# Perceiver layer on eight cores: the four rope and norm tables on another queue, their scaling ahead of the first weight piece

## Chip, cores and metric

The kernel runs on the 8 cores of one Trainium2 chip. Each core handles 4 of the 32 batch entries and holds all weights for itself; the cores do not exchange data. A time is the device time in microseconds of the slowest core, so what counts is how late the last core is.

## What is computed

The layer has three parts with a residual after each: cross-attention with rope, a selective scan, and a block of self-attention with a mixture of experts. Only the opening of the first part is touched. Cut to it:

```python
h = layernorm(x)                                  # x: 64 tokens of 256 per batch entry
q = rms_norm((h @ wq).reshape(B, L, 16, 128), q_norm_w)
k = rms_norm((h @ wk).reshape(B, L, 4, 128), k_norm_w)
v = (h @ wv).reshape(B, L, 4, 128)
k_ctx = rms_norm((ctx @ wk_ctx).reshape(B, T, 4, 128), k_norm_w)
v_ctx = (ctx @ wv_ctx).reshape(B, T, 4, 128)
q = q * cos + rotate_half(q) * sin
k = k * cos + rotate_half(k) * sin
... attention over the context's keys and, causally, the own ones; then the output projection
```

The kernel multiplies cos and sin by the norm weights once (and by the attention's scale for q), so that norm weight and rope become one multiplication each.

## The kernel before

**Tokens and weights.** A core's 256 tokens lie in two tiles of 128. All weights are cut into pieces that run through a ring of 12 slots (class `Weights`): `load` (L103) has SP's queue fetch a piece of 512 KB, `round` (L108) has ScalarE write its rounded high part, `rest` (L112) has VectorE (or POOL) write the low part, which is the difference. TensorE multiplies high by high, high by low and low by high (`product`, L123).

**Cross-attention** (`cross_attention`, L284) walks over 8 steps, each one a group of heads and a token tile. Piece 0 holds wq of the first group, piece 1 its wk, wv and the two weights of the context, piece 2 wq of the second group. Each engine runs a program written out by hand, in order; semaphores join them. The opening, ahead of the loop over steps:

- SP (L361 to L375) issues the loads of token tile 0, piece 0, the first half of the context, piece 1, the four tables (cos, sin, and the two norm weights broadcast over 128 partitions; each lands as 64 KB), pieces 2 and 3, token tile 1, the second half of the context, pieces 4 to 11, and then small tables for later stages.
- ScalarE issues the load of the identity (L388), loads its function table, rounds piece 0, writes the high part of x (`x_split`) and of the context (`context_split`), rounds piece 1, and then squares q, the context's keys and k out of PSUM (`project_q`, `project_context`, `project_kv`, by `square`, L397) before it rounds pieces 2 and 3.
- VectorE (L619 to L635) takes the moments of token tile 0, normalises it, writes the low parts of piece 0, of x, of the context and of piece 1, waits for the four tables, scales them with six instructions (L629 to L631), and goes on with the rope of q (`project_q` and `rope`, L523).
- POOL computes the reciprocal roots and issues two small loads (L668, L669), the identity and a mask converted to the matmul's type.
- TensorE turns x (L722) and runs the products for q, for the context and for k and v of step 0 (L126). They write into two PSUM banks in turn, so the kv product needs the bank that q's product filled: it starts when ScalarE and VectorE have read that bank.

The semaphore `tab_in` counts the landings of the four tables, 16 each, whatever queue they come from; `tabs` tells that both scaled sets are written.

Of the kernel before, what the change touches and what calls it, by code (L numbers as in the profile page):

```python
# [18 lines left out]
ALU = mybir.AluOpType  # L19
# [3 lines left out]
P = 128  # L23
# [6 lines left out]
HD = 128  # L30
# [31 lines left out]
class Kit:  # L62
# [5 lines left out]
    def sb(self, name, shape, dt=F32):  # L68
        return self.ctx.enter_context(self.nc.sbuf_tensor(f"{self.tag}_{name}", shape, dt))
# [4 lines left out]
    def sem(self, name):  # L74
        return self.ctx.enter_context(self.nc.semaphore(f"{self.tag}_{name}"))

    def sems(self, name, n=2):
        return [self.sem(f"{name}{j}") for j in range(n)]
# [205 lines left out]
def cross_attention(nc, X, xd, d, w, tables, first):  # L284
# [6 lines left out]
    with ExitStack() as ctx:  # L291
# [3 lines left out]
        cosw, sinw, normw = ([sb(f"{n}{j}", [P, HD]) for j in range(2)] for n in ("cosw", "sinw", "normw"))  # L295
        cos, sin = sb("cos", [P, HD]), sb("sin", [P, HD])
# [23 lines left out]
        x_in, ctx_in, tab_in, tabs, mask_in = sems("x_in"), sems("ctx_in"), sem("tab_in"), sem("tabs"), sem("mask_in")  # L320
# [39 lines left out]
        @block.sync  # L360
        def _(sp):  # L361
            x_src = xd.rearrange("(t p) n -> p t n", p=P)
            sp.dma_start(X[:, 0, :], x_src[:, 0, :]).then_inc(x_in[0], 16)
            w.load(sp, 0)
            sp.dma_start(ctx_raw[:, :, CT_TILE[0]], d["ctxT"][:, :, CT_TILE[0]]).then_inc(ctx_in[0], 16)
            w.load(sp, 1)
            for dst, src in ((cos, d["cos"]), (sin, d["sin"]), (normw[0], d["qnorm"].partition_broadcast(P)),
                             (normw[1], d["knorm"].partition_broadcast(P))):
                sp.dma_start(dst[:, :], src).then_inc(tab_in, 16)
            for j in range(2, 4):  # L370
                w.load(sp, j)
            sp.dma_start(X[:, 1, :], x_src[:, 1, :]).then_inc(x_in[1], 16)
            sp.dma_start(ctx_raw[:, :, CT_TILE[1]], d["ctxT"][:, :, CT_TILE[1]]).then_inc(ctx_in[1], 16)
            for j in range(4, SLOTS):
                w.load(sp, j)  # L375
            load_tables(sp, tables, d)
            for j in range(SLOTS, 2 * SLOTS - 1):
                name, g = XA_PIECES[j - SLOTS]
                if name == "o":
                    sp.wait_ge(wo_done, XA_LAST[g] + 1)  # L380
                else:
                    bank, before = j_use[name, XA_LAST[g]]
                    sp.wait_ge(J_full[bank], before + 1)
                w.load(sp, j)

        @block.scalar
        def _(act):
            act.dma_start(ident[:], d["ident"]).then_inc(tables["ident_in"], 16)  # L388
            act.preload_act_table_set("natural_log_exp_and_others")

            def x_split(t):
# [107 lines left out]
        def _(dve):  # L499
# [4 lines left out]
            def moments(t):  # L504
                dve.wait_ge(x_in[t], 16)
                dve.bn_stats(stats[:, t, :], X[:, t, :]).then_inc(stat_full, 1)
                dve.wait_ge(stat_full, t + 1)
                dve.memset(scrap[:, t:t + 1], 0.0)
                dve.bn_aggr(mv[:, t, :], stats[:, t, :]).then_inc(mv_full, 1)

            def normalise_tokens(t):
                dve.wait_ge(rstd_full, t + 1)
                dve.tensor_scalar(xn[:, t, :], X[:, t, :], mv[:, t, 0:1], rstd[:, t:t + 1], ALU.subtract, ALU.mult).then_inc(xn_full, 1)

            def x_split(t):
                bank, n = j_use["x", t]
                dve.wait_ge(J_act[bank], n + 1)
                dve.tensor_tensor(XT[:, LO, :, t * P:(t + 1) * P], J[bank][:, 0:DIM].rearrange("p (c n) -> p c n", c=KD),  # L518
                                  XT[:, HI, :, t * P:(t + 1) * P], ALU.subtract).then_inc(J_dve[bank], 1)

            half = HD // 2
# [97 lines left out]
            clear_other_batch()  # L619
            moments(0)  # L620
            normalise_tokens(0)
            w.rest(dve, 0)
            x_split(0)
            context_split(0)
            w.rest(dve, 1)
            dve.wait_ge(tab_in, 4 * 16)

            for j, scale in enumerate((HD ** -0.5, 1.0)):
                dve.scalar_tensor_tensor(cosw[j][:], cos[:], scale, normw[j][:], ALU.mult, ALU.mult)  # L629
                dve.scalar_tensor_tensor(sinw[j][:, :half], sin[:, :half], scale, normw[j][:, half:], ALU.mult, ALU.mult)  # L630
                dve.scalar_tensor_tensor(sinw[j][:, half:], sin[:, half:], scale, normw[j][:, :half], ALU.mult, ALU.mult).then_inc(tabs, 1)  # L631
            dve.wait_ge(tabs, 2)
            project_q(0)
            project_context(0)
# [224 lines left out]
def load_tables(sp, tables, d):  # L859

    for name, src in (("w_x", d["xproj"].rearrange("(k p) n -> p k n", p=P)), ("w_dt", d["dtproj"]), ("dt_bias", d["dtbias"]),
                      ("alog", d["alog"].rearrange("(k p) n -> p k n", p=P)), ("skip", d["skip"]),
                      ("ln1", d["ln1"]), ("ln2", d["ln2"]),
                      ("wr", d["wr"].rearrange("(k p) n -> p k n", p=P))):
        sp.dma_start(tables[name][:], src).then_inc(tables["plain_in"], 16)
# [852 lines left out]
```

## Time and profile before

| | us |
|---|---|
| median of 3 runs | 315.12 (313.81 to 315.62) |
| the profiled execution | 314.69 |
| its span, slowest core (core 2) | 312.9 |
| spans of the 8 cores | 308.1 to 312.9 |
| busy: TensorE / VectorE / ScalarE / POOL | 265.2 / 193.7 / 175.3 / 166.5 |

The span runs from a core's first instruction to its last; the time of an execution is somewhat longer than its slowest span. Busy times are those of core 2 and say little here, as the change touches only the first 20 us; the rows below are taken from there.

### The profile page before, as it was taken

What the parts mean: (1) busy time and instruction counts of PE and PEld (TensorE: products, weight loads), DVE (VectorE), ACT (ScalarE), POOL (GpSimd) and SP (SyncE); (2) the same over time, 40 slices, a digit from 0 to 9 for tenths busy, and PEclk for the clock granted to TensorE, in tenths of its full rate; (3) what the DMA queues carried; (4) which work ended last, traced back from release to release, by engine and by line L of the source; (5) the groups of instructions that cost most, each with busy time, mean ns of one, the idle gap of its engine ahead of it and who ended that gap; (6) DMA issues with size and microseconds to landing.
All of it is one profiled execution on the core that took longest, in us unless ns stands there. A gap on an engine that the chain in (4) does not pass through costs nothing. (4 is left out here: it accounts for less than half of the span.)

```text
span 312.9 us, 5574 instructions; the slowest of 8 cores (308.1 to 312.9 us)
## 1 busy us (share of the span) xinstructions
PE 265.2 (85%) x1922; PEld 243.1 (78%) x1922; DVE 193.7 (62%) x429; ACT 175.3 (56%) x542; POOL 166.5 (53%) x186
## 2 busy tenths in 40 slices
PE   4639797989999696776876899999998699999995
PEld 4429686878888585564655799999998699999994
DVE  2567767767767537997996444444445345767672
ACT  2363967867867675855520255555555256666631
POOL 3077676977876531456553057777665205443432
PEclk9756999999999899695557999999999999999999
DMA  6997452341233012000000020333333406654001
GB/s 155 269 319 256 81 168 69 108 154 62 68 134 104 32 69 69 1 2 0 0 0 2 0 69 2 137 117 103 101 101 103 153 0 161 194 160 145 2 0 36
DMA packets 11708, 28.98 MB, mean 93 GB/s; under 512 B 2368, under 2 KB 4672, under 8 KB 11456
## 3 DMA queue, kind: packets, MB, share of 16 engines
q1 hardware_dynamic: 10848, 26.16, 26.6%
q0 software_dynamic: 688, 2.39, 3.1%
q8 instruction: 16, 0.26, 0.4%
q14 instruction: 12, 0.10, 0.1%
q10 hardware_dynamic: 144, 0.07, 0.1%
HBM read 29.13 MB, written 0.26 MB: 94 GB/s over the span
## 5 line engine op out<-in xcount | busy, mean ns | idle before, releaser
L110 ACT ACTIVATE w_high<-w_raw 128x1024 fp32r<-128x1024 f32 (+1 forms) x53 | 50.2, 951 | 6.3 <-DMA w_raw<-w_attn_dram 6.3
L115 POOL TENSOR_TENSOR w_low<-w_raw,w_high 128x1024 fp32r<-128x1024 f32 (+1 forms) x22 | 49.1, 2232 | 7.6 <-ACT w_high L110 6.7
L115 DVE TENSOR_TENSOR w_low<-w_raw,w_high 128x768 fp32r<-128x768 f32 (+1 forms) x31 | 38.8, 1255 | 7.4 <-ACT w_high L110 7.4
L1546 POOL TENSOR_TENSOR me_HH<-me_hw,me_HH 128x256 fp32r<-128x256 f32 x25 | 22.2, 886 | 37.8 <-ACT me_HH L1448 37.7
L126 PE MATMUL xa_J<-w_high,xa_XT 128*128 128x512 f32 (+1 forms) x64 | 21.7, 390 | 7.6 <-DVE w_low L115 2.9
L126 PE MATMUL sa_J<-sa_HT,w_high 128*128 128x256 f32 x128 | 24.9, 292 | 0.9 <-DVE sa_HT L1241 0.9
L1285 POOL TENSOR_TENSOR sa_PR<-sa_PR,sa_rinv 128x256 f32<-128x256 f32 x16 | 9.8, 615 | 27.6 <-DVE sa_rinv L1218 27.6
L947 ACT ACTIVATE ss_decay<-si_dt,A 128x126 f32<-128x126 f32 x64 | 19.6, 391 | 7.5 <-POOL si_dt L263 4.7
L1069 PE MATMUL ss_Y<-ident,ss_cs 128*128 128x128 f32 x64 | 17.2, 425 | 7.2 <-POOL ss_cs L1036 7.2
L1036 POOL TENSOR_TENSOR ss_cs<-ss_cy 128x256 f32<-128x256 f32 x14 | 14.4, 1030 | 16.2 <-DVE ss_cy L983 16.2
L996 DVE TENSOR_TENSOR_SCAN ss_state<-ss_decay,ss_bx 128x512 f32<-128x512 f32 x16 | 21.7, 1354 | 2.1 <-POOL ss_bx L1025 2.1
L126 PE MATMUL me_ACC<-w_high,me_HH 128*128 128x256 f32 x100 | 22.4, 287 | 0.2
L1069 PEld LDWEIGHTS ss_Y<-ident,ss_cs 128*128 128x128 f32 x64 | 13.5, 300 | 10.1 <-POOL ss_cs L1036 10.0
L1448 ACT ACTIVATE me_HH<-me_hw 128x256 fp32r<-128x256 f32 x25 | 10.5, 419 | 18.7 <-DVE me_hw L1513 18.3
L126 PEld LDWEIGHTS sa_J<-sa_HT,w_high 128*128 128x128 f32 x128 | 19.8, 191 | 1.1 <-DVE sa_HT L1241 1.1
L126 PEld LDWEIGHTS xa_J<-w_high,xa_XT 128*128 128x128 f32 x64 | 12.5, 205 | 9.9 <-DVE xa_XT L518 3.2
L1175 ACT ACTIVATE sa_PR<-sa_S,sa_nmax 128x128 f32<-128x128 f32 x32 | 11.5, 365 | 14.1 <-DVE sa_nmax L1213 14.1
L126 PE MATMUL me_G<-me_HT,w_high 128*128 128x256 f32 x100 | 19.0, 284 | 0.4 <-issue 0.4
L398 ACT ACTIVATE xa_sq<-xa_J 128x128 f32<-128x128 f32 x56 | 14.8, 294 | 7.6 <-DVE xa_t L529 5.1
L126 PE MATMUL me_U<-me_HT,w_high 128*128 128x256 f32 x100 | 18.9, 282 | 0.0
L1513 DVE TENSOR_TENSOR me_hw<-me_C,me_hu 128x256 f32<-128x256 f32 x22 | 9.3, 425 | 15.1 <-PE me_C L1575 15.0
L126 PE MATMUL sa_J<-sa_HT,w_low 128*128 128x256 f32 x64 | 18.2, 284 | 0.0
(240 smaller groups left out, 879.7 us busy)
## 6 DMA issues: line engine op xcount, KB each, us to landing
w_raw<-w_attn_dram SPq DMA_DIRECT2D x28, 512.0 KB, 4.5
w_raw<-w_moe_dram SPq DMA_DIRECT2D x25, 384.0 KB, 3.5
sel_e<-sel_e_dram POOLq DMA_DIRECT2D x1, 1408.0 KB, 6.4
sel_bc<-sel_bc_dram POOLq DMA_DIRECT2D x1, 768.0 KB, 9.2
xa_ctx_raw<-ctxT_dram SPq DMA_DIRECT2D x2, 256.0 KB, 9.6
X<-x_dram SPq DMA_DIRECT2D x2, 128.0 KB, 6.9
out_dram<-X SPq DMA_DIRECT2D x1, 256.0 KB, 2.2
w_x<-xproj_dram SPq DMA_DIRECT2D x1, 160.0 KB, 12.6
```

Source lines behind the costliest of these rows:

```text
L110: act.activation(self.part(HI, j), self.raw(j), ACT.Copy).then_inc(self.rounded, 1)
L115: engine.tensor_tensor(self.part(LO, j), self.raw(j), self.part(HI, j), ALU.subtract).then_inc(self.ready(j)[0], 1)
L126: last = pe.matmul(out, lhs(a), rhs(b), start=start and (a, b) == THREE[0], stop=stop and (a, b) == THREE[-1], **kw)
L398: return act.activation(sq[:, head, :], src, ACT.Square, scale=HD ** -0.5, accum_out=ss[s % 2][:, head, :])
L947: last = act.activation(decay[q % DECAY_RING][:, m, :, 1:], inputs[t].dt[:, half, :].rearrange("p (b l) -> p b l", l=LEN)[:, :, 1:], ACT.E ...
L996: dve.tensor_tensor_scan(state[q % RING][:].rearrange("p m t -> p (m t)"), decay[q % DECAY_RING][:].rearrange("p m b l -> p (m b l)"), bx[ ...
L1036: pool.tensor_tensor(cs[q % RING][:], cy[q % RING][:, 0:2, :], cy[q % RING][:, 2:4, :], ALU.add).then_inc(cs_full, 1)
L1069: mm = pe.matmul(Y[:, t, half, :], cs[q % RING][:, m, :], ident[:], start=False, stop=q % PER_HALF == PER_HALF - 1 and m == 1, skip_group_ ...
L1175: last = act.activation(PR[h % 2][:, t, :], S[h % 2][:, t * P:(t + 1) * P], ACT.Exp, bias=nmax[h % 2][:, t:t + 1], accum_out=rsum[h % 2][: ...
L1285: pool.tensor_tensor(PR[h % 2][:], PR[h % 2][:], rinv[h % 2][:, :, None].broadcast_to([P, NT, P]), ALU.mult).then_inc(pr_full, 1)
L1448: act.activation(HH[i % 2][:, HI], hw[i % 2][:], ACT.Copy).then_inc(hh_hi, 1)
L1546: pool.tensor_tensor(HH[i % 2][:, LO], hw[i % 2][:], HH[i % 2][:, HI], ALU.subtract).then_inc(hh_full, 1)
```

## The change

The four loads move from SP's program to ScalarE's, right behind the identity's load and ahead of the load of the function table. VectorE's wait for them and its six scaling instructions move from behind the low part of piece 1 to a place ahead of the low part of piece 0. Sizes, buffers and counts of the semaphores stay.

```diff
@@ SP
             w.load(sp, 1)
-            for dst, src in ((cos, d["cos"]), (sin, d["sin"]), (normw[0], d["qnorm"].partition_broadcast(P)),
-                             (normw[1], d["knorm"].partition_broadcast(P))):
-                sp.dma_start(dst[:, :], src).then_inc(tab_in, 16)
             for j in range(2, 4):
@@ ScalarE
             act.dma_start(ident[:], d["ident"]).then_inc(tables["ident_in"], 16)
+            for dst, src in ((cos, d["cos"]), (sin, d["sin"]), (normw[0], d["qnorm"].partition_broadcast(P)),
+                             (normw[1], d["knorm"].partition_broadcast(P))):
+                act.dma_start(dst[:, :], src).then_inc(tab_in, 16)
             act.preload_act_table_set("natural_log_exp_and_others")
@@ VectorE
             normalise_tokens(0)
+            dve.wait_ge(tab_in, 4 * 16)
+            for j, scale in enumerate((HD ** -0.5, 1.0)):
+                dve.scalar_tensor_tensor(cosw[j][:], cos[:], scale, normw[j][:], ALU.mult, ALU.mult)
+                dve.scalar_tensor_tensor(sinw[j][:, :half], sin[:, :half], scale, normw[j][:, half:], ALU.mult, ALU.mult)
+                dve.scalar_tensor_tensor(sinw[j][:, half:], sin[:, half:], scale, normw[j][:, :half], ALU.mult, ALU.mult).then_inc(tabs, 1)
             w.rest(dve, 0)
             x_split(0)
             context_split(0)
             w.rest(dve, 1)
-            dve.wait_ge(tab_in, 4 * 16)
-
-            for j, scale in enumerate((HD ** -0.5, 1.0)):
-                ...
             dve.wait_ge(tabs, 2)
             project_q(0)
```

## Rows read from the trace of the kernel before

**Rows 1.** Cores: span from first to last instruction, mean granted TensorE clock

```profile
core 2: 312.9 us, clock 0.911
core 3: 308.1 us, clock 0.937
```

**Rows 2.** Chain of waits, first piece, cores 2 and 3: start us, us, what

```profile
245.69 0.92 ACT me_sqs L1427 x4
...
240.92 0.92 ACT me_sqs L1427 x4
```

**Rows 3.** Timeline, core 2: start us, us, engine line op out<-in [idle before <-releaser]

```profile
5.23 0.41 DVE L513 TENSOR_SCALAR xa_xn<-X,xa_mv,xa_rstd 128x256 f32<-128x256 f32 x1 [1.01 <-POOL xa_rstd L665]
...
7.52 1.06 ACT L110 ACTIVATE w_high<-w_raw 128x1024 fp32r<-128x1024 f32 x1 [5.06 <-DMA w_raw<-w_attn_dram]
...
8.61 1.23 DVE L115 TENSOR_TENSOR w_low<-w_raw,w_high 128x1024 fp32r<-128x1024 f32 x1 [2.97 <-ACT w_high L110]
...
10.60 1.06 ACT L110 ACTIVATE w_high<-w_raw 128x1024 fp32r<-128x1024 f32 x1 [1.23 <-DMA w_raw<-w_attn_dram]
...
11.50 0.63 PE L126 MATMUL xa_J<-w_high,xa_XT 128*128 128x512 f32 x1
11.70 1.23 DVE L115 TENSOR_TENSOR w_low<-w_raw,w_high 128x1024 fp32r<-128x1024 f32 x1 [0.93 <-ACT w_high L110]
...
14.31 0.29 DVE L629 SCALAR_TENSOR_TENSOR xa_cosw<-xa_cos,xa_normw 128x128 f32<-128x128 f32 x1 [1.39 <-DMA xa_normw<-knorm_dram]
...
15.38 0.69 DVE L526 TENSOR_TENSOR xa_t<-xa_J,xa_cosw 128x512 f32<-128x512 f32 x1
...
15.66 0.41 PE L126 MATMUL xa_J<-w_high,xa_CT 128*128 128x256 f32 x1
...
16.32 0.42 DVE L529 TENSOR_TENSOR xa_t<-xa_J,xa_sinw 128x256 f32<-128x256 f32 x1
...
16.77 0.28 ACT L398 ACTIVATE xa_sq<-xa_J 128x128 f32<-128x128 f32 x1 [5.10 <-DVE xa_t L529]
...
17.97 0.58 PE L126 MATMUL xa_J<-w_high,xa_XT 128*128 128x256 f32 x1 [1.89 <-ACT xa_sq L398]
```

**Rows 4.** Timeline, core 3 (first two) and core 5 (last)

```profile
12.10 0.29 DVE L629 SCALAR_TENSOR_TENSOR xa_cosw<-xa_cos,xa_normw 128x128 f32<-128x128 f32 x1
...
13.17 0.69 DVE L526 TENSOR_TENSOR xa_t<-xa_J,xa_cosw 128x512 f32<-128x512 f32 x1
...
14.58 0.29 DVE L629 SCALAR_TENSOR_TENSOR xa_cosw<-xa_cos,xa_normw 128x128 f32<-128x128 f32 x1 [1.96 <-DMA xa_normw<-knorm_dram]
```

**Rows 5.** Windows of 1 us, core 2: engines busy; last: granted clock, DMA share, GB/s

```profile
4.00:5.00 1.00, 1.00 (x6) 1.00 (x6) 0.18 (x2) 0.00 (x0) 0.56 (x2) 1.00 0.10 37
...
10.00:11.00 1.00, 0.78 (x3) 0.67 (x4) 0.77 (x2) 0.40 (x1) 0.00 (x0) 1.00 1.04 255
...
14.00:15.00 1.00, 1.00 (x6) 1.00 (x6) 0.69 (x5) 0.00 (x0) 0.00 (x0) 0.50 1.10 339
```

**Rows 6.** Timeline, core 2, DMA issues and the table load, 0 to 6 us

```profile
0.75 0.40 ACTq L388 DMA_DIRECT2D ident<-ident_dram  x1
1.18 1.28 ACT L389 ACT_TABLE_LOAD   x1 [1.18 <-PEq L1712]
2.98 0.43 SPq L369 DMA_DIRECT2D xa_cos<-cos_dram  x1
...
5.12 0.61 SPq L369 DMA_DIRECT2D xa_normw<-knorm_dram  x1
```

**Rows 7.** Page, costliest groups: xcount | busy us, mean ns | idle before, what ended it

```profile
L110 ACT ACTIVATE w_high<-w_raw 128x1024 fp32r<-128x1024 f32 (+1 forms) x53 | 50.2, 951 | 6.3 <-DMA w_raw<-w_attn_dram 6.3
```

**Rows 8.** DMA issues, core 2, to 60 us: KB each, us to landing

```profile
ident<-ident_dram ACTq DMA_DIRECT2D x1, 64.0 KB, 3.0
...
xa_normw<-knorm_dram SPq DMA_DIRECT2D x1, 64.0 KB, 9.2
...
xmask_r<-xmask_dram POOLq DMA_DIRECT2D x1, 32.0 KB, 10.5
```

More of the change, by code:

```diff
@@ L621, in _ @@
             normalise_tokens(0)
[L622 to L625, printed above, removed]
             dve.wait_ge(tab_in, 4 * 16)
@@ L631, in _ @@
                 dve.scalar_tensor_tensor(sinw[j][:, half:], sin[:, half:], scale, normw[j][:, :half], ALU.mult, ALU.mult).then_inc(tabs, 1)
+            w.rest(dve, 0)
+            x_split(0)
+            context_split(0)
+            w.rest(dve, 1)
             dve.wait_ge(tabs, 2)
```

## The prediction

> **What bounds the kernel now.** I read the cores first [rows 1]. They end between 308.1 and 312.9 us, and the slowest, core 2, sets the time: span 312.9 in an execution that took 314.69, so 1.79 us lie around the span. Then the chain of waits [rows 2]. Its first piece starts at 245.69 us on core 2 and at 240.92 on core 3; behind it comes one row of TensorE work, which the change does not touch. The change acts in the first 20 us, so the question is whether a gain there is carried to 245 us. The cores answer it. The first rope multiplication starts at 15.38 us on core 2 and at 13.17 on core 3 [rows 3, 4], 2.21 apart; at the head of the chain they are 4.77 apart. So the lead of core 3 was not eaten by a later wait but has grown, and its mean granted clock is the higher one (0.937 against 0.911) [rows 1]. I take it that a shift of the opening goes through one to one.
>
> Then the opening on core 2, in order of time [rows 3]. VectorE has nothing to do from 5.64 (5.23 + 0.41) to 8.61, because ScalarE, which rounds piece 0 ahead of it, itself waits 5.06 us for that piece to land. Then come the low parts of pieces 0 and 1, the second one ending at 12.93 (11.70 + 1.23). The product for q has been finished since 12.13. VectorE now waits 1.39 us more, for the last table, and scales from 14.31 to 15.38: six instructions, 1.07 us. Only then does the rope start. On core 5 this wait is 1.96; on core 3 the row of the scaling has no wait at all, because its table had landed [rows 4].
>
> **What the change removes, adds and moves.** Removed from between the second low part and the rope: the wait (1.39 us on core 2, 1.96 on core 5, nothing on core 3) and the scaling (1.07 on all). If the tables have landed by the time VectorE is through with the first normalisation, the same 1.07 us fall into its idle stretch of 2.97 us and cost nothing; that cover is used up if the tables land after 7.54 (8.61 - 1.07).
>
> What is late next, on core 2: the rope can start at 12.95 instead of 15.38, a shift of 2.43. It takes 1.36 us to its last part's end (16.74), ScalarE's squares of q begin right behind it (16.77), and kv starts when they are done, 1.20 after they began (17.97). The product for the context is independent of all this; it runs to 16.07 (15.66 + 0.41), with the clock at 0.50, the 1.2 GHz level [rows 3, 5]. Before, the kv product waited behind it until 17.97 for those squares, as its row says. After, they are done at about 15.5 (12.95 + 1.36 + 1.20), and TensorE is what is late: kv starts at 16.07. The gain at that point is 17.97 - 16.07 = 1.90, not 2.43. From kv on, the order is the old one (square and rope of k, pieces 2 and 3), so 1.90 is what goes into the rest. Core 5 has more to lose and gains more, core 3 has only the 1.07; so core 2 stays the slowest by this sum.
>
> The four DMAs. On SP four issues go (2.98 to 5.73 on core 2) [rows 6], so pieces 2 and 3 are issued up to 2.8 us sooner. I cost that at nothing: all 53 roundings together waited 6.3 us for a landing [rows 7], which is pieces 0 and 1 alone (5.06 + 1.23) [rows 3]. On ScalarE's queue they come behind the identity table's issue (0.75 to 1.15). One issue is 0.43 to 0.61 in the rows, so they end between 2.9 and 3.6 us; its function table load of 1.28 us then ends by about 4.9 instead of 2.46. ScalarE's first work starts at 7.52, so this too is hidden; without that cover it would be 2.4 us. POOL's queue keeps its order.
>
> What no row shows is how fast four small tables land on ScalarE's queue while SP's pours pieces 0 and 1 through the same engines. The bounds: 3.0 us from issue to landing, the identity table on that very queue before the rush; 9.2, the last table in SP's queue; 10.5, a small table on POOL's queue in the rush [rows 8]. Issued at about 2.7, the last table then lands between 5.7 and 13.2 us. I take the end near the identity table, some 4 us, landing at 6.7 to 7.5, since it is the same queue and size, and since the DMA engines moved only 37 GB/s from 4 to 5 us against 339 later [rows 5]: there is a hole that the tables can use.
>
> The other price is on the weights. The tables are 256 KB; ahead of piece 1 they could hold it up by 256/255 = 1.0 us at the rate of 10 to 11 us [rows 5], or not at all if they fit into the hole. Piece 1 landing (10.60 on core 2) decides when the rope starts: each microsecond costs one. I take 0.3, since most of the tables should be through before piece 0 ends.
>
> Sum on core 2: -1.90 + 0.3 = -1.6. From 314.69 that is 313.1. The median of the runs shown is 315.12, 0.43 above the profiled execution; as the next median may lie at either, I say 313.2.
>
> **A rule against it.** In SP's queue the last table needs 9.2 us, the identity on ScalarE's only 3.0 [rows 8], which reads as if the queue made the difference. The Trainium skill, "DMA: Bandwidth & Descriptors", section "Issuing engines are not separate DMA queues", says that loads from all issuing engines interleave on the same DMA engines, and that another issuer saves only issue time. By that rule the tables land with the weights beside them, and the sum would be the second rival's. The rows do not decide it: the identity load ran before the rush.
>
> **Rivals.** *The tables land in the middle.* If the last one lands at T after 7.54, VectorE scales at T + 1.07, and the first low part, x's low part and the q product follow (8.61 to 12.13 in [rows 3], 3.52 us): the rope starts at T + 4.6. That overtakes 12.95 from T = 8.4 and loses everything at T = 10.8. For T = 9.5 the rope starts at 14.1, and the time is about 314.69 - 1.0 = 313.7, from 313.2 to 314.7.
>
> *The early wait becomes the bound.* From T = 10.8 the kernel is slower than before: the first weight piece, whose product needs no table, is queued behind VectorE's wait, and with it TensorE and, through x's low part, ScalarE and POOL. At the far bound, T = 13.2, the rope starts at 17.8, 2.4 later than now: 317.1. For it speaks POOL's 10.5 us [rows 8]; if each DMA engine serves the two queues in turn, the tables end about when piece 1 does, at 10.6. Against it: all tables are issued by 3.6 us, ahead of most of the weight traffic, and POOL's table was issued only in the thick of it, on a queue of another kind. Time: 314.5 to 317.1, say 315.5. A longer idle stretch of TensorE in front of the q product could add to it, as the clock stood at 0.50 at 14 us already [rows 5].
>
> *Little of it arrives.* Core 3 did not wait for the tables at all [rows 4]. If the slowest core of an execution is one like this, or the clock of another stretch sets who is slowest, only the scaling counts: 314.69 - 1.07 + 0.3 = 313.9, within 313.6 to 315.
>
> **How the numbers follow.** First case 0.45, own range 312.2 to 314.0 (2.43 gained and no delay of the weights; 1.0 lost to them). Middle 0.20. Early wait 0.22. Little 0.13. About 0.5% (1.6 us) is what a measurement of this kernel can tell from no change; that puts the bound at 313.55 against the median. Faster by more: three quarters of the first case (0.34), a fifth of the middle (0.04), a quarter of the last (0.03): 0.41. Slower by more (over 316.7 by the median, or over 316.3 by the profiled execution): most of the early wait once the clock's part is added, 0.16. Within: 0.43. The range from 312.0 to 316.4 takes in all but the ends of the first and third case.
>
> **What would show it.** Right: the six scaling instructions sit between 5.6 and 8.6 us; the first low part has only ScalarE as its releaser; the rope follows the low part of piece 1 with no gap; on cores at the 0.50 clock kv follows the context product directly; the head of the chain starts near 244 us. The first step falls if VectorE's scaling is released by a table's DMA after 7.5 us, and the forecast falls with it if that is after 8.4. The weights' step falls if ScalarE's rounding of piece 1 starts more than half a microsecond later than 10.6. The one-to-one step falls if the rope starts 2 us sooner and the chain's head does not.

## The result, and the profile after

The changed kernel takes 319.35 us (median of 4 runs, 318.58 to 319.9) against 314.98 for the kernel before beside it: a ratio of 1.0147, 95% interval 1.0123 to 1.0171, or 4.4 us more. The profiled execution took 318.58, and its slowest core is core 6. First the cores (span, mean granted clock), of which core 3 is the first to end, and the first piece of the chain of waits on core 6 (start, length, what); they answer [rows 1] and [rows 2].

```profile
core 3: 314.0 us, clock 0.916
...
core 6: 317.0 us, clock 0.900
```

```profile
249.61 0.92 ACT me_sqs L1426 x4
```

Now the opening on core 6, from the timeline (start, length, engine, line, what; in brackets the idle time before it and what ended it). Behind the edit most lines of the file have moved by one to five numbers: the scaling's first instruction is L624 now. These rows answer [rows 3] and [rows 6].

```profile
2.63 0.45 ACTq L388 DMA_DIRECT2D xa_normw<-knorm_dram  x1
3.11 1.28 ACT L389 ACT_TABLE_LOAD   x1 [3.11 <-issue]
...
6.25 1.06 ACT L110 ACTIVATE w_high<-w_raw 128x1024 fp32r<-128x1024 f32 x1 [1.85 <-DMA w_raw<-w_attn_dram]
...
12.56 1.06 ACT L110 ACTIVATE w_high<-w_raw 128x1024 fp32r<-128x1024 f32 x1 [1.05 <-DMA w_raw<-w_attn_dram]
14.40 0.29 DVE L624 SCALAR_TENSOR_TENSOR xa_cosw<-xa_cos,xa_normw 128x128 f32<-128x128 f32 x1 [8.56 <-DMA xa_normw<-knorm_dram]
...
15.36 1.22 DVE L115 TENSOR_TENSOR w_low<-w_raw,w_high 128x1024 fp32r<-128x1024 f32 x1
...
16.96 0.80 PE L126 MATMUL xa_J<-w_high,xa_XT 128*128 128x512 f32 x1 [8.65 <-DVE xa_XT L518]
...
19.26 0.63 PE L126 MATMUL xa_J<-w_high,xa_XT 128*128 128x512 f32 x1
...
20.01 0.69 DVE L526 TENSOR_TENSOR xa_t<-xa_J,xa_cosw 128x512 f32<-128x512 f32 x1 [1.36 <-PE xa_J L126]
...
24.00 0.29 DVE L526 TENSOR_TENSOR xa_t<-xa_J,xa_cosw 128x128 f32<-128x128 f32 x1 [0.22 <-ACT xa_sq L398]
```

ScalarE has rounded piece 0 by 7.31 (6.25 + 1.06), but its low part stands behind VectorE's wait for the tables, which lasts 8.56 us and ends at 14.40 with the landing of the last table. The low part of x follows the one of piece 0 on VectorE, and TensorE, which waits for it, is idle for 8.65 us. The old wait of 1.39 us has been exchanged for one six times as long, with everything behind it. Rope to rope, q's has gone from 15.38 [rows 3] to 20.01, and the head of the chain from 245.69 [rows 2] to 249.61. In the product for q the granted clock reads 0.50 (third number from the end; core 6, 18 to 19 us):

```profile
18.00:19.00 1.00, 1.00 (x4) 0.81 (x3) 0.64 (x1) 0.00 (x0) 0.00 (x0) 0.50 1.00 369
```

The DMA issues on core 6 (KB each, us from issue to landing) answer [rows 8]: each table takes longer than the one before it, the last nearly four times the identity's 3.0.

```profile
xa_cos<-cos_dram ACTq DMA_DIRECT2D x1, 64.0 KB, 4.7
xa_sin<-sin_dram ACTq DMA_DIRECT2D x1, 64.0 KB, 5.0
xa_normw<-qnorm_dram ACTq DMA_DIRECT2D x1, 64.0 KB, 8.1
xa_normw<-knorm_dram ACTq DMA_DIRECT2D x1, 64.0 KB, 11.8
```

On core 3, where the tables came soonest, the same order shows, with piece 1 rounded from 10.57 and the scaling from 11.18; over the eight cores the scaling starts at 11.2 to 15.0 us, 0.4 to 1.8 us after the rounding of piece 1 on the same core.

```profile
10.57 1.06 ACT L110 ACTIVATE w_high<-w_raw 128x1024 fp32r<-128x1024 f32 x1 [1.32 <-DMA w_raw<-w_attn_dram]
11.18 0.29 DVE L624 SCALAR_TENSOR_TENSOR xa_cosw<-xa_cos,xa_normw 128x128 f32<-128x128 f32 x1 [5.91 <-DMA xa_normw<-knorm_dram]
...
16.78 0.69 DVE L526 TENSOR_TENSOR xa_t<-xa_J,xa_cosw 128x512 f32<-128x512 f32 x1 [1.36 <-PE xa_J L126]
```

### The profile page after: what moved, and what is told of

Read it like the earlier page. It is cut to its first block and busy times, and to the rows that moved or that the text cites. A ratio compares the mean times of both kernels' runs of the same rounds, so it can differ in the third digit from the quotient of the medians.

```text
span 317.0 us, 5574 instructions; the slowest of 8 cores (314.0 to 317.0 us)
## 1 busy us (share of the span) xinstructions
PE 265.8 (84%) x1922; PEld 244.3 (77%) x1922; DVE 193.7 (61%) x429; ACT 174.9 (55%) x542; POOL 166.2 (52%) x186
## 5 line engine op out<-in xcount | busy, mean ns | idle before, releaser
L126 PEld LDWEIGHTS xa_J<-w_high,xa_XT 128*128 128x128 f32 x64 | 12.6, 205 | 15.6 <-DVE xa_XT L518 10.0
L1068 PEld LDWEIGHTS ss_Y<-ident,ss_cs 128*128 128x128 f32 x64 | 13.5, 299 | 10.4 <-POOL ss_cs L1035 10.2
L685 POOL TENSOR_TENSOR xa_t<-xa_t 128x512 f32<-128x512 f32 x8 | 10.6, 1326 | 17.7 <-DVE xa_t L529 17.6
L1174 ACT ACTIVATE sa_PR<-sa_S,sa_nmax 128x128 f32<-128x128 f32 x32 | 11.5, 363 | 14.1 <-DVE sa_nmax L1212 14.1
```

The costliest lines, as they stand in the source:

```text
L126: last = pe.matmul(out, lhs(a), rhs(b), start=start and (a, b) == THREE[0], stop=stop and (a, b) == THREE[-1], **kw)
L685: pool.tensor_tensor(t1[s % 2][:, 0:4, :], t1[s % 2][:, 0:4, :], t2[s % 2][:, 0:4, :], ALU.add).then_inc(t_sum, 1)
L1068: mm = pe.matmul(Y[:, t, half, :], cs[q % RING][:, m, :], ident[:], start=False, stop=q % PER_HALF == PER_HALF - 1 and m == 1, skip_group_ ...
L1174: last = act.activation(PR[h % 2][:, t, :], S[h % 2][:, t * P:(t + 1) * P], ACT.Exp, bias=nmax[h % 2][:, t:t + 1], accum_out=rsum[h % 2][: ...
```

## The experiments

The theory behind the first four: each DMA engine serves ScalarE's and SP's queue in turn, row by row. Ahead of the end of piece 1 SP has 512 rows in flight (piece 0 and piece 1 with 128 rows of 4 KB each, the context with 256 of 1 KB); the tables are 512 rows of 512 B. Taken in turn, one for one, both lists would end together.

**The order alone.**

```diff
 (changed kernel, on SP)
             w.load(sp, 1)
+            for dst, src in (cos, sin, both norm weights): sp.dma_start(...)
 (on ScalarE)
-            for dst, src in (cos, sin, both norm weights): act.dma_start(...)
```

> Half of the change alone: the scaling and its wait stand ahead of the low part of weight piece 0, the four tables stay on SP's queue behind piece 1. Theory (turns: the DMA engines serve ScalarE's and SP's queue packet by packet in turn, so the tables land about with piece 1 on either queue, and the early wait then holds everything): the last table lands at 10.8 to 14.6 us as in the kernel before, the rope starts 5.6 us later, at 16.4 to 20.2, and the time is 318 to 319.5, nearly the whole loss. Rival (the loss comes from ScalarE's queue, through weights that land later): piece 1 lands at 10 to 10.6 and the time is 315 to 316.

Measured: 1.0097 (1.0069 to 1.0125), 317.59 us. On the slowest core, core 2:

```profile
9.90 1.06 ACT L110 ACTIVATE w_high<-w_raw 128x1024 fp32r<-128x1024 f32 x1 [0.63 <-DMA w_raw<-w_attn_dram]
...
13.00 0.29 DVE L624 SCALAR_TENSOR_TENSOR xa_cosw<-xa_cos,xa_normw 128x128 f32<-128x128 f32 x1 [7.48 <-DMA xa_normw<-knorm_dram]
...
18.60 0.69 DVE L526 TENSOR_TENSOR xa_t<-xa_J,xa_cosw 128x512 f32<-128x512 f32 x1 [1.36 <-PE xa_J L126]
```

Piece 1 is on time (rounded from 8.5 to 10.3 us over the cores, 9.8 to 10.6 before), and the rope is 5.6 us behind the landing, as expected. The early wait makes about two thirds of the loss, a little less than the theory's 318 to 319.5.

**The queue alone.**

```diff
 (changed kernel, on VectorE)
             normalise_tokens(0)
-            dve.wait_ge(tab_in, 4 * 16)
-            ... the six scaling instructions
             ...
             w.rest(dve, 1)
+            dve.wait_ge(tab_in, 4 * 16)
+            ... the six scaling instructions
```

> The other half alone: the tables on ScalarE's queue, wait and scaling at their old place behind the low part of piece 1. Theory: the last table lands at 11 to 15 us, piece 1 at 10.6 to 13.9, the rope starts at the later of the table and piece 1 + 2.35, and 1.07 after that: 14 to 17.3 against 13.1 to 15.7 before; time 315 to 316.5. Rival (ScalarE's queue is the cause): 318 to 319.5 like the whole change. Rival (the queue is better and only the order is bad): below 314.5.

Measured: 1.0043 (1.0018 to 1.0069). The slowest core, core 5:

```profile
13.65 1.06 ACT L110 ACTIVATE w_high<-w_raw 128x1024 fp32r<-128x1024 f32 x1 [3.03 <-DMA w_raw<-w_attn_dram]
...
15.88 0.28 DVE L628 SCALAR_TENSOR_TENSOR xa_cosw<-xa_cos,xa_normw 128x128 f32<-128x128 f32 x1
16.94 0.69 DVE L526 TENSOR_TENSOR xa_t<-xa_J,xa_cosw 128x512 f32<-128x512 f32 x1
```

Here the scaling waits for no table; it follows the low part of piece 1, and that piece is rounded from 13.65 where it was 10.60 [rows 3]. Over the cores this rounding starts at 10.3 to 13.8. So the queue, with the broadcast loads on it, has a price of its own, the weights' delay. The two halves, 0.97 and 0.43%, add up to about the whole 1.47%.

**Half the rows.**

```diff
 (changed kernel, on ScalarE)
-            four loads of 128 rows of 512 B
+            for dst, src in ((rope_in, d["rope"]), (norm_in, d["norms"].partition_broadcast(P))):
+                act.dma_start(dst[:, :], src).then_inc(tab_in, 16)     # rows of 1 KB
```

> The changed kernel with the same 256 KB in half the packets: cos and sin side by side in one table, both norm weights in one vector, so two loads of 1 KB rows on ScalarE's queue in place of four of 512 B. Theory (turns by packet): 16 packets per DMA engine in place of 32, so the last table lands beside the first half of the context, at 7.5 to 9.5 us in place of 11.2 to 15.0; the rope starts at 13 to 15, and the time is 313 to 315.5. Rival (turns by bytes, or the engines simply too full): the landing stays at 11 to 15 and the time at 318 to 319.5.

Measured: 1.0015 (0.9993 to 1.0037). Most of the loss is gone, but the scaling starts only at 9.6 to 11.7 us, later than expected, and piece 1 is rounded from 12.7 to 13.8. The windows of 1 us on core 2 (last: granted clock, DMA share, GB/s) show why turns alone don't explain it:

```profile
7.00:8.00 1.00, 1.00 (x8) 0.92 (x6) 0.00 (x0) 0.61 (x1) 0.00 (x0) 1.00 1.67 36
8.00:9.00 1.00, 0.12 (x2) 0.00 (x0) 0.00 (x0) 0.71 (x2) 0.00 (x0) 1.00 0.20 14
```

With weights queued, the engines moved 36 and 14 GB/s: something stood. It is not this core alone: over the eight cores the two windows read 17 to 176 and 14 to 138 GB/s.

**Tables first, in SP's own queue.**

```diff
 (changed kernel, on SP; ScalarE's four loads go)
             sp.dma_start(X[:, 0, :], x_src[:, 0, :]).then_inc(x_in[0], 16)
+            for dst, src in (cos, sin, both norm weights): sp.dma_start(...)
             w.load(sp, 0)
```

> The early scaling of the changed kernel, but the four loads on SP's queue directly behind token tile 0 and ahead of weight piece 0, where nothing can take turns with them. Theory: in one queue each engine works in order, so the tables land by 5 to 6.5 us and the scaling hides in VectorE's idle stretch; piece 0 and piece 1 land up to 1 us later (piece 1 at 11 to 11.6), the rope starts at 13.3 to 14, and the time is 313 to 314. Rival (early small loads hold up the weights by more than their share): piece 1 at 12 or later, time 315 to 316.

Measured: 1.0041 (1.0015 to 1.0066), the rival's figure and a miss of the theory: piece 1 is rounded from 12.2 to 14.9 us, the scaling starts at 6.9 to 9.6. The issues of core 4 point at the two norm weights, which are read by a broadcast, 128 times from one row in DRAM:

```profile
xa_cos<-cos_dram SPq DMA_DIRECT2D x1, 64.0 KB, 2.3
xa_sin<-sin_dram SPq DMA_DIRECT2D x1, 64.0 KB, 2.7
xa_normw<-qnorm_dram SPq DMA_DIRECT2D x1, 64.0 KB, 4.5
xa_normw<-knorm_dram SPq DMA_DIRECT2D x1, 64.0 KB, 7.0
```

That gave a second theory, one line: reads of the same row wait for one another. The next four runs replace the row by 128 equal ones in DRAM, with everything else as it was.

```diff
-  (normw[0], d["qnorm"].partition_broadcast(P)), (normw[1], d["knorm"].partition_broadcast(P))
+  (normw[0], d["qnorm"]), (normw[1], d["knorm"])      # in DRAM: the vector 128 times
```

**The changed kernel with own rows.**

> The changed kernel with one difference in the data's layout: the two norm weights stand in DRAM as 128 equal rows, as cos and sin have rows of their own, so that no load reads one 512 B line 128 times. Loads, packets, bytes and queues stay. New theory (one line: the 128 packets that all read the same 512 B wait for one another in memory and hold up what shares the DMA engines): both norm tables land within about 1 us of each other, the last by 7 to 9 us in place of 11.2 to 15.0, piece 1 by 10 to 11.5; the rope starts at 12.8 to 14.5, and the time is 312.5 to 314.5. First theory (turns by packet between the two queues): the landing stays with piece 1, at 10.5 to 15, and the time at 317 to 319.5.

Measured: 1.0119 (1.0074 to 1.0164). The one line was not the main cause: the scaling starts at 11.1 to 13.6 us, and on core 6

```profile
11.17 1.06 ACT L110 ACTIVATE w_high<-w_raw 128x1024 fp32r<-128x1024 f32 x1 [0.96 <-DMA w_raw<-w_attn_dram]
12.21 0.29 DVE L624 SCALAR_TENSOR_TENSOR xa_cosw<-xa_cos,xa_normw 128x128 f32<-128x128 f32 x1 [6.33 <-DMA xa_normw<-knorm_dram]
```

the last table again lands about with piece 1. What own rows take off is the late end (15.0 becomes 13.6; piece 1 is rounded from 10.6 to 13.1, where it was 13.9).

**Two wide loads with own rows.**

> Two loads of 1 KB rows on ScalarE's queue, early scaling, and the norm weights as 128 rows. One line: both land by 6 to 8.5 us, the gap of the DMA engines between 7 and 9 us (in which they moved next to nothing) is gone, piece 1 lands by 10 to 11.5 in place of 12.7 to 13.8, rope at 12.5 to 14, time 312 to 313.5. Turns: as with the own rows of 512 B, only earlier; no change against the two wide loads, 315.

Measured: 0.9989 (0.9962 to 1.0015), no difference from the kernel before; the scaling starts at 7.0 to 8.6 us. Piece 1 is rounded from 9.8 to 12.6, in part later than expected. On core 3 the issue of the norm weights, the high part of the context, and the same two windows as above:

```profile
xa_norm_in<-norms_dram ACTq DMA_DIRECT2D x1, 128.0 KB, 6.9
```

```profile
10.56 0.63 ACT L443 ACTIVATE xa_CT<-xa_ctx_raw 128x512 fp32r<-128x512 f32 x1 [1.62 <-DMA xa_ctx_raw<-ctxT_dram]
```

```profile
7.00:8.00 1.00, 1.00 (x7) 1.00 (x5) 0.00 (x0) 0.39 (x1) 0.00 (x0) 1.00 1.09 239
8.00:9.00 1.00, 0.36 (x2) 0.07 (x1) 0.43 (x3) 0.94 (x2) 0.00 (x0) 1.00 0.84 258
```

Over the eight cores the windows now read 235 to 352 and 217 to 322 GB/s. Between this run and the one with own rows of 512 B the bytes and the queue are equal, the rows and the loads half as many, and the last landing moves from 11.1 to 13.6 down to 7.0 to 8.6, 4.5 us on the mean. One of these 4.5 is the earlier issue (1.66 for 2.62 us). That wider rows are simply quicker is no explanation for the rest: on SP's queue alone, in the last two runs below, two wide loads land 1.1 us sooner than four, and are issued 0.9 to 1.8 us sooner. What is left fits turns, and turns by rows better than by whole loads: taken load by load, the second wide load would land with the context, but it is there at 8.57 and the context at 10.56. Whether a turn is one row or a few is not shown. Between this run and the first with two wide loads only the source of the norm weights differs, and the standstill is gone: that is the broadcast. Both are there.

**Tables first with own rows.**

> Tables first in SP's queue with the early scaling, and the norm weights as 128 rows. One line: the four tables land by 4.5 to 5.5 us (cos and sin did by 4.5, the norm weights took until 6.9 to 9.6), piece 0 by 6.5 to 8.5, piece 1 by 10 to 11.5, the rope starts at 12.5 to 14, time 312 to 313.5. If small packets as such hold up the weights: piece 1 stays at 12 to 15 and the time at 315.

Measured: 1.0001 (0.997 to 1.0033). The tables land early, the scaling starts at 5.9 to 6.5, with 3.3 us for the last load on core 6 where it had been 7.0 on core 4 above (3.3 to 3.9 over the cores, for 4.3 to 7.0):

```profile
xa_normw<-knorm_dram SPq DMA_DIRECT2D x1, 64.0 KB, 3.3
```

But piece 1 is rounded from 11.5 to 12.4, not 10 to 11.5, and nothing is won. On core 6 one step of the prediction is seen that the changed kernel, with its late rope, did not reach: with the clock at 0.50 in the context product (14 to 17 us), the kv product follows it directly (16.55, then 16.76), and k's rope follows q's by 4.96 us (13.72 to 18.68), where on core 2 before it was 4.67 (15.38 [rows 3] to 20.05).

```profile
16.55 0.41 PE L126 MATMUL xa_J<-w_high,xa_CT 128*128 128x256 f32 x1
16.76 0.41 PE L126 MATMUL xa_J<-w_high,xa_XT 128*128 128x256 f32 x1
```

**The kernel before with own rows.**

> The kernel before with the norm weights as 128 rows in DRAM and nothing else. One line: the last table lands within 1 us of the third, at 10.5 to 11.5 on all cores (now 10.8 to 14.6), pieces 2 and 3 come up to 2.5 us sooner, no core waits for tables behind the low part of piece 1, the rope starts at 13 to 13.8, and the time is 312 to 313.5. Turns: in one queue nothing takes turns, so no difference, 314 to 315.

Measured: 0.9963 (0.9944 to 0.9982). On its slowest core, core 1, the scaling has no wait left, nor on any other:

```profile
12.88 0.28 DVE L629 SCALAR_TENSOR_TENSOR xa_cosw<-xa_cos,xa_normw 128x128 f32<-128x128 f32 x1
...
13.94 0.69 DVE L526 TENSOR_TENSOR xa_t<-xa_J,xa_cosw 128x512 f32<-128x512 f32 x1
```

In the kernel before, five of the eight cores waited for the last table (1.00 to 1.96 us). The wait that the change set out to remove thus came from the broadcast in the main, though not always: in the run with four loads below, also with own rows, two cores wait for it (0.64 and 0.98 us). Without the broadcast the loads may stay where they were.

**What can still be hidden.** From the kernel before with own rows, k's three scaling instructions go behind the rope of q; once with four loads, once with two wide ones on SP.

```diff
             dve.wait_ge(tab_in, 4 * 16)
-            for j, scale in enumerate((HD ** -0.5, 1.0)): ... scale both sets
-            dve.wait_ge(tabs, 2)
+            scale_tables(0, HD ** -0.5)
+            dve.wait_ge(tabs, 1)
             project_q(0)
+            scale_tables(1, 1.0)
             project_context(0)
+            dve.wait_ge(tabs, 2)
             project_kv(0)
```

> The same with four loads of 512 B rows, that is the before kernel with own rows and k's scaling moved behind the rope of q, nothing else. The rope starts about 0.5 us sooner than with own rows alone (12.4 to 13.9), at 11.9 to 13.5; time 311.5 to 313.2. If the last table, which lands up to 12.5 us, is waited for on the slowest core, the split gains nothing there and the time stays at 312.5 to 313.5.

> From the kernel before, with what the runs so far point to: tables on SP's queue behind piece 1 as before, but as two loads of 1 KB rows, the norm weights as 128 rows in DRAM, and only q's three scaling instructions ahead of the rope of q, k's three behind it, where VectorE waits about 2 us for ScalarE. Piece 1 lands at 9 to 10.6 us, undisturbed; the tables land by 9.5 to 11.5, ahead of the end of its low part; q's rope starts 0.53 us behind that, at 11.9 to 13.3; time 311 to 313. Rival (split and width gain nothing, as TensorE's context product ends last where the clock is at 0.50): as the before kernel with own rows, 312.3 to 313.5.

Measured: 0.9939 (0.9917 to 0.9961) with four loads and 0.9936 (0.9915 to 0.9956) with two, 312.66 and 312.57 us: both beat the kernel before and the changed one. On SP's queue the width makes no difference to the time that the intervals could show; the last table lands at 10.2 to 12.1 us with two loads and at 11.3 to 13.5 with four. On core 4 of the run with two:

```profile
13.26 0.29 DVE L628 SCALAR_TENSOR_TENSOR xa_cosw<-xa_rope_in,xa_norm_in 128x128 f32<-128x128 f32 x1
13.85 0.69 DVE L527 TENSOR_TENSOR xa_t<-xa_J,xa_cosw 128x512 f32<-128x512 f32 x1
15.12 0.28 DVE L628 SCALAR_TENSOR_TENSOR xa_cosw<-xa_rope_in,xa_norm_in 128x128 f32<-128x128 f32 x1
```

q's rope is 0.59 us behind the scaling's start, not 1.07. How much of the gain over 0.9963 is the split's is not settled, as the intervals overlap; and k's rope, with which the opening ends, starts at 16.4 to 17.9 us with own rows alone, at 16.8 to 18.7 with the split and four loads, at 16.0 to 18.6 with two. A gain of the split is not shown there.

## Why the prediction was wrong

*A shift of the opening passes one to one:* right on the whole. From the slowest core before to the slowest after, k's rope came 3.95 us later (24.00 for 20.05 on core 2 before, below), the head of the chain 3.92 (249.61 for 245.69). That these two agree so closely is in part luck, as they are different cores: on the mean of the eight, k's rope came 4.2 us later and the spans grew by 4.9, and on a single core the two differ by up to 2.6 us (core 3).

```profile
10.22 0.50 PE L126 MATMUL xa_J<-w_high,xa_XT 128*128 128x512 f32 x1 [1.88 <-DVE xa_XT L518]
...
20.05 0.29 DVE L526 TENSOR_TENSOR xa_t<-xa_J,xa_cosw 128x128 f32<-128x128 f32 x1 [0.89 <-ACT xa_sq L398]
```

*ScalarE's issues are hidden:* right. Its table load ended at 4.39 (3.11 + 1.28), and it then waited 1.85 us more for piece 0.

*The tables land at 6.7 to 7.5 us:* this is the step that failed; they landed at 11.2 to 15.0, and the scaling did not fall into VectorE's idle stretch but held up all that follows it. The step took the identity's 3.0 us as the nearest row because queue and size were the same. But that row was the first load of an empty system, and what decides is the company: the tables shared the engines, in turn, with 512 longer rows. Even the far bound, 13.2, was too low (15.0). Part of that is the delay that the broadcast adds, but own rows too landed up to 13.6. The broadcast had left a sign in the kernel before that I read as the queue's: on core 2 the four tables took 6.2, 6.9, 6.6 and 9.2 us; the last one, the second broadcast, was late, though all four are of one size and in one queue.

*A rule against it:* the Trainium skill, "DMA: Bandwidth & Descriptors", section "Issuing engines are not separate DMA queues", was cited and given away to a rival. The traces agree with it: from a queue of their own the tables ended VectorE's wait at 11.2 to 15.0 us, and from behind piece 1 in SP's queue, in the run with the order alone, at 10.6 to 13.9. The same page, section "Queues, rings and completion order", says that an engine goes round its queues packet by packet; by that, half as many rows in two wide loads should land sooner, and they did (7.0 to 8.6 us for 11.1 to 13.6, with own rows).

*The weights' delay, 0.3 us, at most 1.0:* mis-sized. Piece 1 is rounded from 10.57 to 13.9 us with the tables on ScalarE's queue, against 9.8 to 10.6 before, 2.2 us later on the mean; the queue alone cost 0.43%. With own rows the mean delay is 1.2, near the 1.0 that the bytes gave, so about half of it belongs to the broadcast. The hole from 4 to 5 us was no free room: with tables and weights both issued by then, the engines still moved only 32 to 206 GB/s in that microsecond over the eight cores.

*The second rival, the early wait as the bound,* is what happened, at 0.22 and with a price too small: 317.1 at its far end, 319.35 measured. Its sum comes out with three corrections, read on core 6, the slowest. The landing is 1.2 us later (14.40 for 13.2). From landing to rope it took 5.61 us (14.40 to 20.01) and not 4.6, as the q product lasted 2.93 us (16.96 to 19.89) for the 1.91 before (10.22 to 12.13): another 1.0. And k's rope follows q's by 3.99 us, not 4.67, which gives 0.7 back. That makes 317.1 + 1.2 + 1.0 - 0.7 = 318.6, and the profiled execution took 318.58; so close a fit of two different cores is in part luck again. The slower q product I put down to the clock: its matmuls start 0.43 us apart, where they were 0.23 apart before, behind 8.65 us of idle TensorE, and the granted clock reads 0.50. On five of the cores it reads 1.00 although the product is as slow there (2.92 us on core 5), so the clock row bears this out on three cores only. The prediction had named the clock and left it out of the sum.

*The gain looked for,* a rope without the wait, was there to be had: 0.37% with own rows in the kernel before, and 0.61 and 0.64% in the two runs that also have k's scaling behind q's rope, a difference that is not settled. It was the load that had to change, not its queue.

## What to carry to other kernels

A short load put on a second queue does not overtake long ones that are in flight on the first: count the rows on both, and expect it to land when the other list has had as many turns. Fewer, wider rows help; a place ahead in the one queue costs the loads behind it. Before a wait is moved ahead of work that doesn't need it, price it at the worst landing that the trace has (here even that was too early), with everything that queues behind the waiting engine, for it replaces a short wait at the right place by the whole transfer time. When one load of equal size lands much later than its neighbours, look at what it reads before looking at the queue.

## What the runs showed of the hardware

A load that broadcasts one DRAM row to 128 partitions holds up the transfers beside it: 17 to 176 and 14 to 138 GB/s over the eight cores in two microseconds of a full queue, against 235 to 352 and 217 to 322 with own rows. That the broadcast is the cause is shown, since nothing else differed; why, and whether it is the one row in DRAM or the form of the read, is not. And 256 KB of tables, half of them broadcast, delayed a weight piece by 3.2 us at worst in the run with the queue alone: its latest rounding starts at 13.84, on core 0, where the latest before was 10.60 [rows 3]. Their bytes would take 1.0 us at the rate of that moment, an estimate from 255 GB/s [rows 5]; with own rows the latest is 13.11, and the mean delay 1.2.

```profile
13.84 1.06 ACT L110 ACTIVATE w_high<-w_raw 128x1024 fp32r<-128x1024 f32 x1 [3.92 <-DMA w_raw<-w_attn_dram]
```
